# The first mixture's closing sum and norm, made inside the position attention pass

## What was changed

The expert pass of the first mixture ends when its results are out; its closing sum is skipped. During its tiles it loads its own input into SBUF in the position layout. Position attention begins with the fetch of both result parts in five chunks, one part issued by SyncE ahead of the constants and one by ScalarE. For each group GpSimd adds the two parts, VectorE adds twice the input and takes mean and variance, GpSimd makes the root and the bias, and ScalarE writes the normed group in place. The stages of each engine are now walked latest group first, with longer lags. The second mixture keeps its closing sum.

```diff
@@ expert_pass, SyncE
+            if normed:
+                for a in range(4):
+                    sp.dma_start(mix.by_position[32 * a:32 * a + 32].rearrange("b n t d -> b n (t d)"),
+                                 src.rearrange("b (n a t) d -> a b n (t d)", a=4, t=4)[a]).then_inc(s_pos, 16)
+                sp.wait_ge(s_pos, 64)
             for i in range(NY):
                 sp.wait_ge(s_o[i], 32 * (NT // NY))
+            if normed:
+                return
@@ position_attention_pass
+        CHUNKS = ((0, 1), (1, 2), (2, 4), (4, 6), (6, 8))
+        def load_parts(eng, t):
+            by_row = results.rearrange("(t b n a q) d -> t a b n (q d)", t=2, b=B, a=4, q=TG)
+            for c, (lo, hi) in enumerate(CHUNKS):
+                for a in range(4):
+                    eng.dma_start(part[t][32 * a:32 * a + 32, lo:hi].rearrange("b n q d -> b n (q d)"), by_row[t, a, :, lo:hi])\
+                       .then_inc(s_part[t][c], 16)
         @block.sync
         def _(sp):
+            load_parts(sp, 0)
             for to, frm in ((ident[:], k["ident"]), (identb[:], k["ident4"][:, 0:P]), (blocks[:], k["blocks"]),
                             (expo[:], k["expo4"])):
                 sp.dma_start(to, frm).then_inc(s_c, 16)
-            for n in range(NG):
-                for a in range(4):
-                    sp.dma_start(x[32 * a:32 * a + 32, n], src[:, 4 * (4 * n + a):4 * (4 * n + a) + TG, :])\
-                      .then_inc(s_x[n], 16)
@@ TensorE
             def turn(n, i):
-                pe.wait_ge(s_x[n], 64)
+                pe.wait_ge(s_x, n + 1)
...
-            skewed([(0, turn), (1, score), (2, turn_p), (3, attend)])
+            skewed([(3, attend), (2, turn_p), (1, score), (0, turn)])
@@ ScalarE
+            load_parts(act, 1)
+            def normed(n, i):
+                act.wait_ge(s_r0, n + 1)
+                for t in range(TG):
+                    ins = nc.scalar.activation(x[:, n, t, :], first[i][:, t, :], ACT.Identity, scale=rstd0[i][:, t:t + 1],
+                                               bias=nmr0[i][:, t:t + 1])
+                ins.then_inc(s_x, 1)
...
-            skewed([(0, turned), (1, exp), (2, p_turned)])
+            skewed([(3, p_turned), (2, exp), (1, turned), (0, normed)])
@@ GpSimd
+            def add_parts(n, i):
+                for t in range(2):
+                    pool.wait_ge(s_part[t][chunk_of(n)], 64)
+                late(pool, s_mv0, n, 2)
+                nc.gpsimd.tensor_tensor(pair[i][:], part[0][:, n], part[1][:, n], ALU.add).then_inc(s_pair, 1)
+            def first_roots(n, i):
+                pool.wait_ge(s_mv0, n + 1)
+                late(pool, s_x, n, 2)
+                nc.gpsimd.tensor_scalar(veps0[i][:], mv0[i][:, :, 1], LN_EPS, None, ALU.add)
+                nc.gpsimd.tensor_scalar(nmean0[i][:], mv0[i][:, :, 0], -1.0, None, ALU.mult).then_inc(s_half0, 1)
...
+                nc.gpsimd.tensor_tensor(rstd0[i][:], veps0[i][:], expo[:], ALU.pow).then_inc(s_half0, 1)
...
+                nc.gpsimd.tensor_tensor(nmr0[i][:], nmean0[i][:], rstd0[i][:], ALU.mult).then_inc(s_r0, 1)
...
+            add_parts(0, 0)
+            pool.wait_ge(s_c, 64)
+            skewed([(4, roots), (0, first_roots), (-1, add_parts)])
@@ VectorE
+            def add_first(n, i):
+                dve.wait_ge(s_pair, n + 1)
+                late(dve, s_x, n, 2)
+                link(nc.vector.scalar_tensor_tensor(out=first[i][:], in0=x[:, n], scalar=2.0, in1=pair[i][:],
+                                                    op0=ALU.mult, op1=ALU.add))
+                for t in range(TG):
+                    ins = nc.vector.bn_stats(stats0[i][:, t, :], first[i][:, t, :])
+                link(ins)
+                late(dve, s_r0, n, 2)
+                for t in range(TG):
+                    ins = nc.vector.bn_aggr(mv0[i][:, t, :], stats0[i][:, t, :])
+                ins.then_inc(s_mv0, 1)
...
-            skewed([(0, peak), (2, add), (3, norm)])
+            skewed([(5, norm), (4, add), (2, peak), (0, add_first)])
@@ decoder_kernel
-        expert_pass(nc, mix, x2, x3)
-
-    position_attention_pass(nc, "position", x3, x4, k)
+        mix.by_position = shared.enter_context(nc.sbuf_tensor("mix0_by_position", [P, S // 16, 4, D], F32))
+        expert_pass(nc, mix, x2, None)
+        position_attention_pass(nc, "position", mix.by_position, results0, x4, k)
```

More of the change, by code:

```diff
@@ L71 @@
     tile_row: object = None
+    by_position: object = None
     @property
@@ L1537, in expert_pass @@
     NGOT = 3
-    PARTS = top + (1 if normed else 0)
     sems = []
@@ L1569, in expert_pass @@
         yo = many("yo", NY, [P, NW, D])
-        got, out = many("got", NGOT, [P, PARTS, QUAD, D]), many("out", 2, [P, QUAD, D])
-        stats, mv = many("stats", 2, [P, QUAD, 6]), many("mv", 2, [P, QUAD, 2])
-        veps, rstd, nmean, nmr = (many(a, 2, [P, QUAD]) for a in ("veps", "rstd", "nmean", "nmr"))
+        if not normed:
+            got, out = many("got", NGOT, [P, top, QUAD, D]), many("out", 2, [P, QUAD, D])
+            stats, mv = many("stats", 2, [P, QUAD, 6]), many("mv", 2, [P, QUAD, 2])
+            veps, rstd, nmean, nmr = (many(a, 2, [P, QUAD]) for a in ("veps", "rstd", "nmean", "nmr"))
         NH = NF * W // 512
@@ L1584, in expert_pass @@
         s_o = [sem(f"results_out{i}") for i in range(NY)]
+        s_pos = sem("by_position")
         s_got = [sem(f"fetched{i}") for i in range(NGOT)]
@@ L1642, in fetch @@
                     sp.dma_start(got[n % NGOT][:, t, :, :], results[r:r + 4 * S, :].rearrange("(b s) d -> s b d", s=S))\
-                      .then_inc(s_got[n % NGOT], 16)
-                if normed:
-                    sp.dma_start(got[n % NGOT][:, top, :, :], src[4 * n:4 * n + 4].rearrange("b t d -> t b d"))\
                       .then_inc(s_got[n % NGOT], 16)
@@ L1764, in finish @@
                 ins.then_inc(s_out, 1)
-            for n in range(NQUAD):
+            for n in range(0 if normed else NQUAD):
                 finish(n)
@@ L1844, in combine @@
                 y = got[n % NGOT]
-                before = y[:, top, :, :] if normed else mix.rows[:, 0, 4 * n:4 * n + 4, 0:D]
-                dve.wait_ge(s_got[n % NGOT], 16 * PARTS * (n // NGOT + 1))
-                then(nc.vector.scalar_tensor_tensor(out=y[:, 0, :, :], in0=before, scalar=2.0 if normed else 1.0,
+                before = mix.rows[:, 0, 4 * n:4 * n + 4, 0:D]
+                dve.wait_ge(s_got[n % NGOT], 16 * top * (n // NGOT + 1))
+                then(nc.vector.scalar_tensor_tensor(out=y[:, 0, :, :], in0=before, scalar=1.0,
                                                     in1=y[:, 0, :, :], op0=ALU.mult, op1=ALU.add))
-                if top == 2:
-                    then(nc.vector.tensor_tensor(y[:, 0, :, :], y[:, 0, :, :], y[:, 1, :, :], ALU.add))
                 for b in range(QUAD):
@@ L1858, in combine, with position_attention_pass @@
                 ins.then_inc(s_mv2, 1)
-            for n in range(NQUAD):
+            for n in range(0 if normed else NQUAD):
                 combine(n)
     release_semaphores(nc, sems)
-def position_attention_pass(nc, tag, src, dst, k):
+def position_attention_pass(nc, tag, x, results, dst, k):
     scale = float(D) ** -0.5
@@ L1886, in position_attention_pass @@
         expo = sb("expo", [P, TG], F32)
-        x, out = sb("x", [P, NG, TG, D], F32), sb("out", [P, NG, TG, D], F32)
+        out = sb("out", [P, NG, TG, D], F32)
+        part = [sb(f"part{t}", [P, NG, TG, D], F32) for t in range(2)]
+        pair, first, stats0, mv0 = two("pair", [P, TG, D]), two("first", [P, TG, D]), two("stats0", [P, TG, 6]), two("mv0", [P, TG, 2])
+        veps0, rstd0, nmean0, nmr0 = (two(n, [P, TG]) for n in ("veps0", "rstd0", "nmean0", "nmr0"))
         xT, p, pT = two("xT", [P, TG * P]), two("p", [P, TG * P]), two("pt", [P, TG * P])
@@ L1896, in position_attention_pass, with chunk_of @@
                              "out_ps", "summed", "variance", "rstd", "normed", "stored", "step"))
-        s_x = [sem(f"x_in{n}") for n in range(NG)]
+        s_pair, s_mv0, s_half0, s_r0, s_x = sem("pair"), sem("variance0"), sem("rstd0_half"), sem("rstd0"), sem("x_normed")
+        CHUNKS = ((0, 1), (1, 2), (2, 4), (4, 6), (6, 8))
+        s_part = [[sem(f"part{t}{c}") for c in range(len(CHUNKS))] for t in range(2)]
         block = ctx.enter_context(nc.Block())
+        def chunk_of(n):
+            return next(c for c, (lo, hi) in enumerate(CHUNKS) if lo <= n < hi)
+        def load_parts(eng, t):
[4 more added lines that the diff above has]
+                       .then_inc(s_part[t][c], 16)
         def late(eng, s, n, back):
@@ L1908, in skewed @@
                 for lag, f in stages:
-                    if 0 <= n - lag < NG:
+                    if max(-lag, 0) <= n - lag < NG:
                         f(n - lag, (n - lag) % 2)
@@ L1985, in p_turned, with roots @@
                 nc.scalar.copy(pT[i][:], pTp[i][:]).then_inc(s_Ps, 1)
```

(14 more changed lines are left out.)

## The computation

```python
# L0_ffn: 8 experts, the best 2 of each token; its own output already holds the residual
    return residual + output                      # output: sum over the 2 chosen experts
...
x = _layernorm(x + _L0_ffn_ref(x, ...), axis=-1)  # so: norm(2 x + result of choice 0 + result of choice 1)
x = _layernorm(x + _L1_attn_ref(x), axis=-1)

def _L1_attn_ref(inputs):                         # the 32 sequences attend to one another at each position
    x = jnp.transpose(inputs, (1, 0, 2))
    scores = jnp.einsum('bsd,btd->bst', x, x) / SQRT_DIM
    attn = jax.nn.softmax(scores, axis=-1)
    out = jnp.einsum('bst,btd->bsd', attn, x)
    return jnp.transpose(out, (1, 0, 2))
```

## Where the time went without the edit

| | |
|---|---|
| time, median of 3 runs | 1625.73 us (1624.54 to 1629.11) |
| the profiled execution's own time | 1625.29 us |
| its span | 1623.2 us |
| busy share of the span | PE 81%, DVE 64%, POOL 59%, ACT 52% |
| last VectorE instruction of the expert tiles ends | 1099.5 us |
| first transpose of position attention | 1157.4 us |
| first instruction of the pass behind it (GpSimd fill) | 1212.5 us |

### One profiled run, no edit

How to read it: one execution, slowest core, us unless ns; L and a number is a source line. 1 busy time by engine, 2 the same in 40 slices (tenths; PEclk the granted TensorE clock), 3 DMA queues, 4 the chain that set the end, 5 groups by cost and what they waited for, 6 DMA issues and landing times. The chain is left out here.

```text
span 1623.2 us, 37523 instructions
## 1 busy us (share of the span) xinstructions
PE 1308.4 (81%) x12507; PEld 914.0 (56%) x12507; DVE 1037.1 (64%) x2456; ACT 848.8 (52%) x2421; POOL 951.3 (59%) x1144
## 2 busy tenths in 40 slices
PE   5999999999999689888777649990347999897590
PEld 2566666667667445555444439990333656564490
DVE  5666666666663267777876546664366888886473
ACT  2565656566667456566553324442324767665253
POOL 3766656666664576668778735554136446566264
PEclk9999999999999889999898869995677999999695
DMA  5333334343110232222110112226323122210333
GB/s 182 138 140 138 141 138 147 131 146 121 72 69 17 54 79 49 59 52 70 49 39 31 33 54 78 72 57 169 97 73 90 53 56 66 58 31 11 103 102 109
DMA packets 172127, 136.85 MB, mean 84 GB/s; under 512 B 62166, under 2 KB 132101, under 8 KB 171939
## 3 DMA queue, kind: packets, MB, share of 16 engines
q1 hardware_dynamic: 165284, 122.51, 24.6%
q0 software_dynamic: 6656, 11.94, 2.2%
HBM read 47.63 MB, written 46.55 MB: 58 GB/s over the span
## 5 line engine op out<-in xcount | busy, mean ns | idle before, releaser
L1409 POOL TENSOR_TENSOR own_pn<-own_p,own_recip 128x512 f32<-128x512 f32 x128 | 133.0, 1039 | 183.6 <-DVE own_recip L1460 183.5
L848 DVE TENSOR_REDUCE cross_negmax<-cross_scores 128x4 f32<-128x512 f32 x256 | 175.2, 685 | 73.7 <-PE cross_scores L487 71.7
L608 ACT ACTIVATE cross_pt<-cross_scoresT 128x512 f32<-128x512 f32 x256 | 152.2, 595 | 72.5 <-PE cross_scoresT L498 71.6
L1368 ACT ACTIVATE own_p<-own_scores,own_negmax 128x128 f32<-128x128 f32 x512 | 181.7, 374 | 5.2 <-DVE own_negmax L1466 5.2
L497 PE MATMUL cross_scoresT<-cross_identb,cross_less 128*128 128x128 bf16 x1024 | 145.8, 223 | 31.7 <-POOL cross_less L720 24.9
L1361 ACT COPY own_pt<-own_turned 128x512 f32<-128x512 f32 x128 | 74.9, 585 | 168.9 <-PE own_turned L1272 168.9
L602 ACT ACTIVATE cross_high<-cross_proj,cross_low_bias,cross_low_rows 128x512 f16<-128x512 f32 x128 | 99.4, 777 | 99.9 <-PE cross_proj L398 98.6
L1263 PE MATMUL own_scores<-own_k,own_q 64*128 64x128 f32 x1024 | 147.9, 285 | 0.0
L498 PE MATMUL cross_scoresT<-cross_q,cross_kblock 128*128 128x128 f16 x1024 | 145.4, 222 | 0.0
L1263 PEld LDWEIGHTS own_scores<-own_k,own_q 64*128 64x128 f32 x1024 | 123.4, 187 | 32.6 <-issue 32.6
L720 POOL TENSOR_TENSOR cross_less<-cross_addmask,cross_negmax 128x512 bf16<-128x512 bf16 x128 | 132.8, 1053 | 11.1 <-DVE cross_negmax L848 6.5
(11 more groups left out here) (331 smaller groups left out, 3915.9 us busy)
## 6 DMA issues: line engine op xcount, KB each, us to landing
own_swapped<-own_crossed SPq DMA_DIRECT2D x256, 128.0 KB, 2.0
slots<-own_unused SPq DMA_DIRECT2D x76, 260.0 KB, 2.3
cross_kblock<-cross_krows SPq DMA_DIRECT2D x256, 32.0 KB, 1.9
cross_wstage<-in_mix_w SPq DMA_DIRECT2D x32, 256.0 KB, 2.9
mix0x_xg<-slots SPq DMA_DIRECT2D x40, 130.0 KB, 2.3
cross_cin<-in_ctx SPq DMA_DIRECT2D x16, 256.0 KB, 2.9
cross_xin<-after SPq DMA_DIRECT2D x16, 256.0 KB, 3.5
mix0x_got<-results SPq DMA_DIRECT2D x16, 256.0 KB, 3.5
```

The costliest lines, as they stand in the source:

```text
L608: nc.scalar.activation(pt[u % 3][:], stp[u % 2][:], ACT.Exp, scale=scale).then_inc(s_exp, 1)
L848: nc.vector.tensor_reduce(negmax[u % NB][:], scp[u % 2][:].rearrange("p (h t) -> p h t", h=HU), AX.X, ALU.max, negate=True).then_inc(s_max, 1)
L1368: ins = nc.scalar.activation(p[i][:, j, :], scp[i][:, j * P:(j + 1) * P], ACT.Exp, scale=1.0, bias=negmax[i][:, j:j + 1], accum_out=total[ ...
L1409: nc.gpsimd.tensor_tensor(pn[i][:], p[i][:], recip[i][:].unsqueeze(2).to_broadcast([P, HU, P]), ALU.mult)\
```

## Forecast, written ahead of the run

The closing sum running alone (48.1 us) was taken to bound the stretch, then VectorE the position pass. Start 1124 + 53 for eight groups + 18 fill and drain gave 1195 instead of 1208, 13 us less: 1613 us, range 1602 to 1624.

## Timing with the edit

The kernel now needs 0.68% less time.

| | before | after |
|---|---|---|
| time, median of 5 runs | 1625.73 us (1624.54 to 1629.11) | 1615.53 us (1612.20 to 1618.04) |
| ratio of after to before, 95% interval | | 0.9932 (0.9915 to 0.9950) |
| the profiled execution's own time | 1625.29 us | 1612.20 us |
| its span | 1623.2 us | 1610.4 us |
| last scatter of results issued | 1101.8 us | 1103.0 us |

The kernel became 10.2 us faster by the medians. The profiled execution was the fastest of its five, so its spans differ by more, 12.8 us. The passes ahead of the change begin and end up to a few microseconds apart from one execution to the next.

The account below looks back on a forecast made before the run.

Parts of the forecast that it names:

- The removal: Between the last expert results and the position pass: closing sum, stores and stage boundary fall away, 48.1 us with TensorE idle.
- the boundary: Stage boundary between the expert block and the position pass: estimated to take 2.5 us.
- The constants behind the fetch: Head of the position pass: four constants wait on the fetch's queue; landing ahead of it would save some 8 us more.
- When real work starts: Start of the position pass: 1104 + 2.5 + 15 + 2 = 1124; until then only the first group's sum is made.
- The fetch: Head of the position pass: fetching both result parts, 4.2 MB near 285 GB/s, lasts about 15 us.
- Who sets the pace: Position pass loop: VectorE stays the limit, 4.68 + 1.95 = 6.6 us a group, 53 us for eight.
- The feared chain through all engines: Position pass loop: VectorE, GpSimd, ScalarE, TensorE chain sets 9.5 us a group, kernel about 1636 us; chance of slower 0.06.
- Fill and drain: Ends of the position pass: 13.4 us in the old pass, perhaps 4.5 more for the deeper pipeline, 18 in the sum.

## Looking back

### Why the prediction was right, with two terms that cancelled

The main cause of the measured 10.2 us: about 43 us of closing sum, store, reload and drained engines fall away, and about 30 us come back in the position pass, 22 of them before its first transpose, most of it the fetch with the constants behind it. From the last scatter's issue to the start of the pass's last norm it was 105.3 us before, 92.4 us after, and 62.6 us in a kernel with the closing sum left out altogether. The prediction of 1613 us with that mechanism held, and 1615.5 was measured. Counted from the last scatter's issue, the pass's last norm had been forecast to end at 93.2 us and ended at 93.5. That it came this close is luck: two terms were wrong by 9 us each, in opposite directions. The terms, point by point:

- **The removal.** The 48.1 us between the first fetch of the old closing sum (1104.02) and the start of the position pass (1152.12) were said to fall away. They did, all but the piece of the boundary that is priced below: the pass began 50.3 us after the last scatter's issue before and 8.5 us after it now.
- **The constants behind the fetch.** They were said to land only when the 4.2 MB had been moved, and that held: they landed about 12 us after their issue, and the first root started at 1134.16 though its statistics were ready at 1119.5. With the constants issued first the kernel took 1602.9 us instead of 1615.5. This one line of order costs 12.7 us, more than the whole change gained, where the forecast had put it at some 8. The Trainium skill, "DMA: Bandwidth & Descriptors", Queues, rings and completion order, states that each DMA engine consumes the descriptors of one queue in order and takes turns between queues. On the order these traces agree: 2 KB of constants took 11.9 us to land behind the parts, and 2.8 us when issued ahead of them. The turns between queues no run tested; whether the constants would have come sooner on another queue beside the full ones was not tried.
- **When real work starts: mis-sized.** The first root was forecast at 1124, 22.2 us after the last scatter's issue, and came 31.2 us after it, at 1134.16. The boundary had been put at 2.5 us, from no row. It took about 6: the results had landed at 1105.2 and the fetch was issued at 1111.45, because GpSimd's sequencer spent 8.6 us in a drain at the end of the block, which in the kernel before ran beside the last norm and stores. The fetch so began 3.8 us later than forecast. With the fetch issued ahead of the barrier it began 2.2 us after the last scatter's issue instead of 8.5, and with the constants out of its way too the kernel took 1599.1 us. The fetch had been put at 15 us, from a share of 0.47 at 134 GB/s scaled up to 285 GB/s. The saturated engines moved 203 to 215 GB/s, and from the first issue (1111.45) to the constants' use (1134.16) it took 22.7 us, where 17 had been forecast for the fetch and the constants.
- **Who sets the pace.** VectorE was named, at 6.6 us a group, and it was VectorE, at 6.3: it was busy 20.3 of 21.0 us in the middle of the pass. With the add of the two parts moved onto VectorE, a group took 7.05 us. The feared chain through all engines at 9.5 us did not come about. The granted clock was low where the pipeline filled, 0.50 from 1134 to 1142 and 0.73 from 1142 to 1154, and there VectorE did wait for others, 2.7 and 2.9 us for the scores of two groups. But the groups still followed each other in 5.3 to 5.8 us.
- **Fill and drain: mis-sized the other way.** 71 us were forecast from the first root to the end of the last norm (eight groups of 6.6 and 18 for filling and draining), and 62.3 were measured. The pace explains 2.5 us of the difference (eight groups of 6.31 instead of 6.6). The other 6 are filling and draining: 62.3 - 8 x 6.31 = 11.8 us instead of 18. While the pipeline fills, VectorE has only part of a group's work, and groups follow each other in 5.3 to 5.8 us; at the end, with no sums left, the last norms follow each other in about 5.15. The forecast added 4.5 us to the old pass's 13.4 for the deeper pipeline and charged the full rate for all eight groups.

Nine microseconds too little at the start and nine too many in the loop gave the right end. With the measured 62.3 us for the loop and all else as forecast, the last norm would have been said to end 84.5 us after the last scatter's issue, 9 us too early.

### What to carry to other kernels

When a large transfer is moved to the head of a pass, issue the few kilobytes that the first instructions need ahead of it, or in the pass before: here that order alone was worth 12.7 us. Work that is merged into a neighbouring pass is paid at the rate of that pass's busiest engine; price it there, and price the filling groups by the work they really hold. Removing a tail can lay bare what ran in its shade, here a drain of GpSimd's queue.

### What the hardware showed that was not expected

The busy share of the DMA engines did not scale to a ceiling. Single transfers of 64 KB moved 134 GB/s at a share of 0.47, which suggests 285 GB/s, but 40 transfers queued by two engines stood at a share of 1.06 with 211 GB/s from 1116 to 1132. With the constants issued first, the first 4 us of the fetch in full flow (1116 to 1120) moved 234 GB/s at a share of 0.88, and the 14.5 us behind them 216 GB/s at 1.02: the fuller queue was the slower one. Why a packet takes longer in a full queue was not tried.

The drain of GpSimd's sequencer at the end of the expert block took 8.60 us in the changed kernel, 8.64 to 8.65 us in four variants of it, and 6.85 us in the kernel before, where its last scatter lay over 40 us back. But it can begin while the engine still works. Counted from the end of GpSimd's last instruction it was 6.6 us in all six traces, whether this was a scatter or a small arithmetic one, so it isn't the wait for the last scatter. At the end of the second expert pass it was about 2.7 us before and after. The first pass issues 80 scatters and the second 32; whether the time goes with their number was not tried.

Issuing a transfer costs the issuing engine about 0.43 us, so 20 of them held SyncE for 9.2 us and ScalarE for 9.4, long enough to delay a barrier.
